# Two chunks per remainder step, and two fp32 chunks instead of four, in the last stage of a fused adaLN block

### What is the reference?

```python
router_scores = softmax(xt @ Wr + br)            # 8192 tokens, 64 experts
fs = _grouped_routing_scores(router_scores)      # chosen scores, normalised per token
up = jnp.einsum('td,edh->teh', xt, Wup) + bup    # h = 32 for each expert
gate = jnp.einsum('td,edh->teh', xt, Wgate) + bgate
h = jax.nn.silu(up) * gate * fs[:, :, None]
out = jnp.einsum('teh,ehd->td', h, Wdown) + fs @ bdown
x = x + gb * out
```

### What does the change do?

`WHOLE` becomes the last two chunks, so 14 are split. ScalarE and GpSimd make high halves and remainders of a whole group in one instruction, and their semaphores count groups. ScalarE's scaling of the finished pair comes after group 3 instead of between chunk 5 and 6, TensorE's turn of the result after chunk 9 instead of 8, and LAG is 7 instead of 6. The weights are loaded in two transfers instead of eight.

```diff
-    WHOLE = [3, 7, 11, 15]
+    WHOLE = [14, 15]
...
-            eng.wait_ge(lo_ready, i * len(SPLIT) + SPLIT.index(k) + 1)
+            eng.wait_ge(lo_ready, i * (len(SPLIT) // GROUP) + k // GROUP + 1)
...
         def low_part(eng, ops, i, k, done):
-            eng.wait_ge(hi_ready, i * len(SPLIT) + SPLIT.index(k) + 1)
-            wait_pairs(eng, down_done, i * CH + k + 1 - RING)
-            ops.tensor_tensor(act_lo[:, k % RING, :], act[:, k % RING, :], act_hi[:, k % RING, :],
-                              ALU.subtract).then_inc(done, 1)
+            eng.wait_ge(hi_ready, i * (len(SPLIT) // GROUP) + k // GROUP + 1)
+            wait_pairs(eng, down_done, i * CH + k + GROUP - RING)
+            ops.tensor_tensor(group_of(act_lo, k), group_of(act, k), group_of(act_hi, k), ALU.subtract).then_inc(done, 1)
...
                 for k in range(CH):
-                    if k in SPLIT:
+                    if k in SPLIT and k % GROUP == 0:
                         low_part(pool, nc.gpsimd, i, k, lo_ready)
...
-                    for c in range(GROUP):
-                        wait_slot_read(dve, i, k + c, first)
+                    wait_slot_read(dve, i, k + GROUP - 1, first)
...
             def high_part(g, k):
-                s.wait_ge(weighted, g + 1)
-                wait_pairs(s, down_done, g + 1 - RING)
-                A(act_hi[:, k % RING, :], act[:, k % RING, :], ACT.Copy).then_inc(hi_ready, 1)
+                s.wait_ge(weighted, g + GROUP)
+                wait_pairs(s, down_done, g + GROUP - RING)
+                A(group_of(act_hi, k), group_of(act, k), ACT.Copy).then_inc(hi_ready, 1)
...
-                    if k in SPLIT:
+                    if k in SPLIT and k % GROUP == 0:
                         high_part(i * CH + k, k)
-                    if k == 5 and not first:
+                    if k == 7 and not first:
                         gate_experts(i - 1, 1 - par)
...
-            LAG = 6
+            LAG = 7
...
-                    if k == 8 and not first:
+                    if k == 9 and not first:
                         turn5(i - 1, 1 - par)
```

More of the change, by code:

```diff
@@ L272, in wait_slot_read, with group_of @@
                 wait_low(eng, *before)
+        def group_of(t, k):
+            return t[:, k % RING:k % RING + GROUP, :]
         def low_part(eng, ops, i, k, done):
-            eng.wait_ge(hi_ready, i * len(SPLIT) + SPLIT.index(k) + 1)
-            wait_pairs(eng, down_done, i * CH + k + 1 - RING)
-            ops.tensor_tensor(act_lo[:, k % RING, :], act[:, k % RING, :], act_hi[:, k % RING, :],
-                              ALU.subtract).then_inc(done, 1)
+            eng.wait_ge(hi_ready, i * (len(SPLIT) // GROUP) + k // GROUP + 1)
+            wait_pairs(eng, down_done, i * CH + k + GROUP - RING)
+            ops.tensor_tensor(group_of(act_lo, k), group_of(act, k), group_of(act_hi, k), ALU.subtract).then_inc(done, 1)
         def weight_piece(i):
@@ L840, in _ @@
             s.dma_start(sel[:], sel_const).then_inc(w_in, 16)
[L841 to L844, removed]
+            s.dma_start(sort_b[:, 0:len(SPLIT) * P], Wdown[:, 0:len(SPLIT) * P]).then_inc(w_in, 16)
+            s.dma_start(down_w[:], Wdown[:, len(SPLIT) * P:CH * P]).then_inc(whole_in, 16)
             s.wait_ge(prep_done, 1)
@@ L851, in high_weights @@
                     if i == 0:
-                        s.wait_ge(w_in, 16 * (3 + len(WHOLE)))
+                        s.wait_ge(w_in, 16 * 4)
                     A(hi, w, ACT.Copy, scale=W_SCALE).then_inc(w_high, 1)
@@ L942, in up_and_gate @@
                       bias=bgate_c[:, k:k + 1], scale=1.0 / W_SCALE).then_inc(gate_ready, 1)
-            s.wait_ge(whole_in, 16 * len(WHOLE))
+            s.wait_ge(whole_in, 16)
             A(down_w[:], down_w[:], ACT.Copy, scale=W_SCALE).then_inc(whole_ready, 1)
```

### What did one profiled run look like?

How to read it: one execution, slowest core, us unless ns; L and a number is a source line. 1 busy time by engine, 2 the same in 40 slices (tenths; PEclk the granted TensorE clock), 3 DMA queues, 4 the chain that set the end, 5 groups by cost and what they waited for, 6 DMA issues and landing times.

```text
span 965.1 us, 15224 instructions
## 1 busy us (share of the span) xinstructions
PE 770.2 (80%) x3308; PEld 373.8 (39%) x3308; DVE 828.4 (86%) x1357; ACT 628.0 (65%) x1114; POOL 647.6 (67%) x714
## 2 busy tenths in 40 slices
PE   3787878866999999999999950001299999999998
PEld 2334444443444444444444420001144444444443
DVE  3568888877999999999999999898788888888974
ACT  2777888963999999999999960000144555454543
POOL 1235445442999999999999960000078888888986
PEclk9978999975999999999999985555599999999999
DMA  7210000000445544544544531920068988898840
GB/s 244 84 52 0 1 0 0 0 0 1 197 196 204 209 196 202 209 198 199 209 200 197 209 159 27 310 98 0 22 200 280 305 278 282 278 305 272 281 163 22
DMA packets 61610, 151.77 MB, mean 157 GB/s; under 512 B 6512, under 2 KB 27920, under 8 KB 61072
## 3 DMA queue, kind: packets, MB, share of 16 engines
q1 hardware_dynamic: 50400, 143.33, 41.3%
q10 hardware_dynamic: 11184, 8.16, 2.7%
HBM read 76.23 MB, written 71.30 MB: 153 GB/s over the span
## 4 chain that ended last, share of the span: by engine, by line
DVE 51%; PE 30%; issue 8%; POOL 5%; ACT 3%; DMA 1%; ACTq 1%; POOLq 0%; SPq 0%; DVEq 0%
DVE sort_a L591 8%; DVE high_banks L596 8%; DVE high_banks L594 8%; DVE sort_a L592 8%; PE low_banks L1180 6%; PE high_banks L1152 5%; PE high_banks L1157 4%; PE high_banks L1159 4%; PE high_banks L1158 4%; PE low_banks L1033 2%; DVE sort_c L491 2%; DVE high_banks L602 1%; DVE high_banks L604 1%; DVE sort_a L599 1%; DVE sort_a L600 1%
## 5 line engine op out<-in xcount | busy, mean ns | idle before, releaser
L409 POOL TENSOR_TENSOR h_ring<-h_ring,s_scan 128x512 f32<-128x512 f32 x256 | 325.6, 1278 | 15.1 <-ACT h_ring L941 8.9
L278 POOL TENSOR_TENSOR sort_b<-sort_a,sort_b 128x512 f16<-128x512 f32 x192 | 227.0, 1211 | 160.7 <-ACT sort_b L969 157.9
L969 ACT ACTIVATE sort_b<-sort_a 128x512 f16<-128x512 f32 x192 | 113.9, 624 | 134.7 <-DVE sort_a L796 121.6
L935 ACT ACTIVATE s_scan<-low_banks,par 128x512 f32<-128x512 f32 x256 | 176.0, 687 | 1.0
L941 ACT ACTIVATE h_ring<-low_banks,par 128x512 f32<-128x512 f32 x256 | 175.9, 687 | 0.8 <-PE low_banks L1083 0.3
L1180 PE MATMUL low_banks<-sort_c,sel 128*128 (+1 forms) x256 | 98.3, 387 | 9.5 <-DVE sort_c L737 5.6
L1081 PE MATMUL low_banks<-h_hi,up_hi 128*128 (+1 forms) x256 | 97.5, 381 | 0.7 <-ACT scores L923 0.7
L1082 PE MATMUL low_banks<-h_lo,up_hi 128*128 (+1 forms) x256 | 97.5, 381 | 0.0
L1083 PE MATMUL low_banks<-h_hi,up_lo 128*128 (+1 forms) x256 | 97.5, 381 | 0.0
L1081 PE MATMUL low_banks<-h_hi,gate_hi 128*128 (+1 forms) x256 | 97.5, 381 | 0.0
L1082 PE MATMUL low_banks<-h_lo,gate_hi 128*128 (+1 forms) x256 | 97.4, 381 | 0.0
(11 more groups left out here) (219 smaller groups left out, 1531.6 us busy)
## 6 DMA issues: line engine op xcount, KB each, us to landing
gated_up<-h_ring SPq DMA_DIRECT2D x128, 512.0 KB, 2.6
h_ring<-gated_up SPq DMA_DIRECT2D x32, 512.0 KB, 4.4
h_hi<-gated_up SPq DMA_DIRECT2D x32, 512.0 KB, 4.7
h_lo<-gated_up SPq DMA_DIRECT2D x32, 512.0 KB, 4.7
xres<-in_x SPq DMA_DIRECT2D x32, 128.0 KB, 2.2
up_hi<-gated_up SPq DMA_DIRECT2D x8, 512.0 KB, 4.3
up_lo<-gated_up SPq DMA_DIRECT2D x8, 512.0 KB, 5.2
gate_hi<-gated_up SPq DMA_DIRECT2D x8, 512.0 KB, 5.4
```

The source lines that it names most:

```text
L278: ops.tensor_tensor(act_lo[:, k % RING, :], act[:, k % RING, :], act_hi[:, k % RING, :], ALU.subtract).then_inc(done, 1)
L409: nc.gpsimd.tensor_tensor(h, h, silu_up[:, k % 4, :], ALU.mult).then_inc(gated_up, 1)
L935: A(silu_up[:, k % 4, :], bank[k % 2][:], ACT.Silu, bias=bup_c[:, k:k + 1], scale=1.0 / W_SCALE).then_inc(silu_done, 1)
```

### How fast was the old version?

| | |
|---|---|
| time, median of 3 | 967.8 us (lowest 964.77, highest 969.4) |
| profiled execution, time | 966.9 us |
| its span | 965.1 us |
| PE, DVE busy | 770.2 us (80%), 828.4 us (86%) |
| ACT, POOL busy | 628.0 us (65%), 647.6 us (67%) |
| last stage, 740 to 940 us: PE busy in each 40 us | 40.0 us |
| the same, POOL | 34.9 to 35.6 us |
| the same, DVE | 31.8 to 34.1 us |
| granted clock there | 1.00 |

### What was expected?

The prediction took TensorE to bound the last stage, with GpSimd as full: 0.5 us a pair comes back against 0.43 saved, about +0.1 a pair or 1 to 2 us in all, giving 969 us, range 961 to 979.

### Did it help?

Run time went up by 3.8%.

The changed kernel takes 1003.5 us (median of 4 runs, 1001.46 to 1005.27) against 967.2 us for the kernel before: a ratio of 1.0375, 95% interval 1.0341 to 1.0409. The forecast was 969 us in a range of 961 to 979.

The account below looks back on a forecast made before the run.

Parts of the forecast that it names:

- TensorE bounds the stage at 16.12 us a pair, and two fp32 chunks fewer make it 15.7: Last stage: two fp32 down matmuls of 0.86 us become six fp16 ones, cutting TensorE's work by 0.43 us a pair.
- the 0.43 us: TensorE's work saved per pair in the last stage by two fewer fp32 chunks; 6.9 us over 16 pairs.
- GpSimd needs 2.05 to 2.25 us for 1024 elements: GpSimd's remainder subtraction in the last stage, estimated from shorter ones; 14.4 to 15.8 us for seven.
- a group's way is 4.9 us, so the seventh remainder comes 0.7 us late and 0.35 us a pair stays: Group's path through VectorE, high half, remainder and semaphores before its first down matmul; GpSimd falls behind, costing 0.35 us a pair.
- the scaling, now behind group 3's high half, reaches the turn 0.2 to 0.3 us late: Scaling of the finished pair waits for group 3's high half, reaching TensorE's turn 0.2 to 0.3 us late.
- The adding up: Late remainder and late scaling together return 0.5 us against 0.43 saved: about +0.1 us a pair, 1 to 2 in all.
- The side on which the time could end otherwise: GpSimd's 1024-element subtraction takes 2.05 us and keeps pace: about 961 us; chance of faster by over 0.5%: 0.2.
- as full as TensorE: GpSimd's load in the last stage, with seven 1024-element subtractions taking 14.4 to 15.8 us a pair.

### Why was the prediction wrong?

**Main cause.** The change made the kernel 36.3 us slower (967.2 to 1003.5 us) because it doubled the length of GpSimd's subtraction, and GpSimd and VectorE hold each other up: a VectorE instruction with two SBUF inputs and a GpSimd subtraction don't run at once, and the later one stands still until the other ends. This is shown by a probe: in the changed kernel, with nothing changed but that four of VectorE's side instructions (those that choose the routing weights of later pairs) read one SBUF tensor instead of two, which makes these weights wrong, the time was 970.0 us, ratio 1.0017 to the kernel before (1.0000 to 1.0033). So 33.5 of the 36.3 us hang on these four instructions. Three of the same four edits in the kernel before gave 0.2%. The shorter own time of the simpler instructions is a small part: the two-input forms take 3.5 us together at their least in any run (scan 1.28, comparisons 0.74 and 0.82, fp16 remainder of the weights 0.70), the one-input forms 3.2 us, so by this estimate the difference is 0.3 to 0.4 us every two pairs, or some 3 us in the stage. That the two engines stand still for each other is read from the traces; the second input's part in it is what the probe shows.

A second sign needs no change of these instructions. With ScalarE's scaling of the finished pair put back to its old place the kernel took 992.7 us, and the pairs took turns: 19.9 us with the scan and both comparisons in it, 16.2 us with the fp16 remainder of the weights alone, against 16.6 and 15.7 in the kernel before. GpSimd's seven subtractions are in both.

The Trainium skill, in "SBUF — State Buffer", section "Who interferes with whom", says that a VectorE instruction with two SBUF inputs contends with a GpSimd instruction that reads SBUF, as its second input comes through an interface that the two share, and that whichever is first keeps it for the whole instruction. The traces agree: a scan whose record opens 0.06 us after a subtraction's took 3.15 us, the next subtraction 3.05 instead of 2.13, and VectorE's product with one input in PSUM stayed at 1.22 us; a two-input product of 0.68 us that ran while GpSimd was idle stayed at 0.68.

**Step: TensorE bounds the stage at 16.12 us a pair, and two fp32 chunks fewer make it 15.7.** The start was right, the consequence not reached. TensorE was busy 33.5 to 36 us in 40 after the change, and 36 to 37 us with the scaling put back. VectorE and GpSimd, each stretched by the other, paced it. With one-input side instructions a pair in the middle took 16.04 us against 16.12 before, so even then only 0.08 of the 0.43 us was had.

**Step: GpSimd needs 2.05 to 2.25 us for 1024 elements.** This was right for the instruction alone: 2.13 us in the trace, 2.135 us as mean without the holds. In the changed kernel its mean was 2.26 us over the stage and 2.31 us in the middle, as some took 2.6 or 3.05.

**Step: a group's way is 4.9 us, so the seventh remainder comes 0.7 us late and 0.35 us a pair stays.** This is the step that failed. The way itself was about right: with one-input side instructions a group that met an idle GpSimd took 4.7 us from its product's start to its remainder's end (781.62 to 786.31). But the sum gave VectorE 1.22 us for a group and nothing for the side instruction that stands ahead of a product, as if those kept their times of before, 0.71 to 1.80 us. They took 1.73 to 2.65 us on average, 9.13 us in place of 4.35 every two pairs. The 2.4 us a pair match the pair's growth of 2.5 us, though that match is only arithmetic; the run with one input is the proof. With the holds gone the run (970.0 us) came within 1 us of the forecast 969, in part by luck: its side instructions are a little shorter than real ones, and its remainders were late twice a pair (20 waits of TensorE's weight loads between 740 and 900 us, 10.0 us in all, 0.7 at the longest), not once.

**Step: the scaling, now behind group 3's high half, reaches the turn 0.2 to 0.3 us late.** TensorE waited 1.7 to 2.1 us for it in the pairs read, because a side instruction stands ahead of group 3's product in nearly every pair (the scan in one, the fp16 remainder of the weights in the next). With the scaling alone put back after group 2 the kernel took 992.7 us, so the place is worth 11 us with long subtractions. Moving the places alone in the kernel before cost 0.6% (973.0 us); without the holds the same places left 3.9 us of waits at the turn in the whole stage, against 52.5. The adding up has a slip besides: 0.35 and 0.2 to 0.3 are 0.55 to 0.65 us, not 0.5, which makes 2 to 3.5 us in all instead of 1 to 2.

**The side on which the time could end otherwise.** The prediction weighed only how fast GpSimd is. It put GpSimd "as full as TensorE"; in the changed kernel GpSimd was busy 33 to 35 us of 40 and not full. Full it was only with short subtractions: with two fp32 chunks and nothing else changed, GpSimd was busy 40 of 40 us and the kernel took 980.5 us; with the changed kernel's subtractions cut in halves, 990.2 us. But with long subtractions the count wasn't the cause: with four fp32 chunks again and the scaling put back, GpSimd idled 9 us in 40 and the kernel took 995.0 us.

**What stays open.** With four fp32 chunks, subtractions in halves and the scaling put back, 984.5 us remained, 17 us over the kernel before. TensorE's weight loads waited 14.6 us for remainders there between 740 and 900 us. Whether that comes of the four fp32 chunks side by side, the longer LAG or the high halves made in twos was not tried. Nor is it shown how much of the time of the kernels with 14 short subtractions is holds.

### What carries over to other kernels?

Before an instruction of GpSimd that reads SBUF is made longer, list VectorE's instructions with two SBUF inputs in that stage, and price each at up to its own time plus the whole GpSimd instruction, and GpSimd's at up to its own plus theirs; both ways of waiting are recorded as busy time, so the share of waits doesn't show them. What it costs depends on what stands behind: the fp16 remainder of the weights was held for 1.9 us, and its pair grew by 0.5. The sign in a trace is one form with several durations: in the kernel before, a scalar_tensor_tensor over 128x512 already took 0.71, 0.74 and 1.10 us by line. Merging two small instructions saves their fixed cost (here 0.1 to 0.2 us in 2.3), and pays for it in how long others are held.

### What did the runs show of the hardware that was not expected?

- A GpSimd subtraction of 128x1024 (fp32 in, fp16 out) took 2.13 us alone and 3.05 us when a VectorE scan with two SBUF inputs came between; a VectorE fp16 scalar_tensor_tensor over 128x512 went from 0.71 to 2.65 us. Both are recorded as longer instructions, not as gaps.
- GpSimd's 128x512 subtraction is 1.13 us from start to start at its quickest, 1.18 us on average where three side instructions have one input, 1.21 us before, and 1.265 us when it never rests. At 1.13 us, 14 of them would be 15.8 us; the pair took 17.3.
- A VectorE tensor_scalar over 128x512 with one SBUF input and no accumulated sum wasn't steady either: 0.48 us at its least, 0.82 us before, 1.17 us in the changed kernel with the scaling put back. With an accumulated sum these instructions stayed at 0.68 to 0.74 us beside the same subtractions. No run takes that difference apart.
- Two repairs of the same chain didn't add: the early scaling gave 11 us, halves gave 13 us, both together 15 us, as GpSimd's pace lay right beneath.
